# Normalised tiles transposed in pairs and split into two parts on leaving PSUM

**Trace summary.** How to read it: one execution, slowest core, us unless ns; L and a number is a source line. 1 busy time by engine, 2 the same in 40 slices (tenths; PEclk the granted TensorE clock), 3 DMA queues, 4 the chain that set the end, 5 groups by cost and what they waited for, 6 DMA issues and landing times.

```text
span 661.4 us, 10684 instructions
## 1 busy us (share of the span) xinstructions
PE 577.5 (87%) x3268; PEld 395.7 (60%) x3268; DVE 561.0 (85%) x1064; ACT 360.0 (54%) x595; POOL 442.8 (67%) x436
## 2 busy tenths in 40 slices
PE   3777799998999999898999999899999989887865
PEld 2445375756757575666757475676657566555544
DVE  3266789999999999999899999999998999997872
ACT  1545684755646475664647475564647566454230
POOL 6464536769586876859587776958687680917356
PEclk9999999999999999999999999999999999998898
DMA  5741313040323214031322304032231400000000
GB/s 153 207 144 29 116 43 103 17 113 30 87 72 85 74 25 134 0 104 54 87 71 58 100 16 118 25 87 71 71 88 32 127 3 14 1 16 1 16 17 16
DMA packets 32889, 43.42 MB, mean 66 GB/s; under 512 B 24423, under 2 KB 24679, under 8 KB 32871
## 3 DMA queue, kind: packets, MB, share of 16 engines
q0 software_dynamic: 10240, 37.76, 19.9%
q1 hardware_dynamic: 22630, 5.43, 3.5%
HBM read 38.98 MB, written 4.19 MB: 65 GB/s over the span
## 4 chain that ended last, share of the span: by engine, by line
POOL 31%; PE 25%; issue 20%; DVE 19%; ACT 3%; DMA 2%; POOLq 1%; DVEq 0%
POOL window L419 15%; PE bank L1002 5%; POOL add L446 4%; POOL add L448 4%; DVE scaled L736 4%; POOL rstd L435 3%; PE bank L1050 3%; PE bank L972 3%; PE bank L948 3%; PE bank L982 2%; DVE normed L739 2%; POOL key_lo L461 2%; DVE normed L738 2%; PE bank L1091 2%; DVE query_lo L713 2%
## 5 line engine op out<-in xcount | busy, mean ns | idle before, releaser
L419 POOL DMA_INDIRECT window<-in_emb,start x128 | 140.7, 1100 | 41.7 <-issue 39.7
L1002 PE MATMUL bank<-down_hi,act_hi 128*128 128x512 f32 x256 | 108.7, 425 | 22.8 <-DVE picked L751 22.2
L435 POOL TENSOR_TENSOR rstd<-variance,minus_half 128x8 f32<-128x8 f32 x32 | 53.9, 1686 | 96.7 <-DVE variance L730 96.7
L501 ACT ACTIVATE window_t<-bank 128x512 f32<-128x512 f32 (+1 forms) x156 | 87.4, 594 | 33.5 <-PE bank L972 33.4
L1002 PE MATMUL bank<-down_hi,act_lo 128*128 128x512 f32 x256 | 101.9, 398 | 0.0
L1002 PE MATMUL bank<-down_lo,act_hi 128*128 128x512 f32 x256 | 101.7, 397 | 0.0
L972 PE MATMUL bank<-ident,window 128*128 128x128 f32 (+1 forms) x640 | 93.3, 279 | 6.7 <-DMA window<-in_emb,start 3.7
L751 DVE TENSOR_TENSOR picked<-bank,weight 128x512 f32<-128x512 f32 x128 | 86.7, 688 | 12.5 <-PE bank L1002 7.8
L446 POOL TENSOR_TENSOR add<-picked 128x512 f32<-128x512 f32 x64 | 88.4, 1381 | 7.9 <-DVE picked L751 7.9
L972 PEld LDWEIGHTS bank<-ident,window 128*128 128x128 f32 (+1 forms) x640 | 75.8, 144 | 21.7 <-DMA window<-in_emb,start 4.4
L1002 PEld LDWEIGHTS bank<-down_hi,act_hi 128*128 128x128 f32 x256 | 48.5, 190 | 53.0 <-issue 38.4
(11 more groups left out here) (148 smaller groups left out, 1165.7 us busy)
## 6 DMA issues: line engine op xcount, KB each, us to landing
out_h<-result SPq DMA_DIRECT2D x16, 256.0 KB
window<-in_emb,start POOLq DMA_INDIRECT x128, 3.9
picked<-in_wd SPq DMA_DIRECT2D x2, 256.0 KB
picked<-in_bd SPq DMA_DIRECT2D x16, 2.0 KB
picked<-in_conv_w SPq DMA_DIRECT2D x1, 144.0 KB
conv_wt<-in_conv_w SPq DMA_DIRECT2D x1, 128.0 KB
picked<-in_w SPq DMA_DIRECT2D x2, 64.0 KB
x_rows<-in_x SPq DMA_DIRECT2D x1, 64.0 KB, 1.9
```

What stands on the lines that cost most here:

```text
L419: eng.indirect_dma_start(out=window[:, t, 0:WINDOW], out_offset=None, in_=emb, in_offset=bass.IndirectOffsetOnAxis(ap=start8[:, t:t + 1], ...
L435: G.tensor_tensor(rstd[s][:, :], variance[s][:, :], minus_half[:, :], ALU.pow)\
L501: S.activation(window_t[0:rows, k, half * HALF:(half + 1) * HALF], bank[BANK_OF[job]][0:rows, :], ACT.Copy).then_inc(free[BANK_OF[job]], 1)
L1002: last = T.matmul(bank[b][:, :], a[:, k, cols], w[:, k, :], start=(k == 0 and n == 0), stop=(k == 1 and n == 2))
```

**Starting point.**

- time, median of 3 (lowest, highest): 665.26 us (664.68, 666.9)
- profiled execution, span: 661.4 us
- TensorE (PE) busy: 577.5 us, 87%
- VectorE (DVE) busy: 561.0 us, 85%
- GpSimd (POOL) busy: 442.8 us, 67%
- ScalarE (ACT) busy: 360.0 us, 54%
- chain that ended last: POOL 31%, PE 25%, issue 20%, DVE 19%, ACT 3%

**Reference program.**

```python
h = tok(x)                    # gather 9 embedding rows per token, 576 -> 64
h = h + attn(layernorm(h))
h = h + ffn(layernorm(h))

# attn: encode(z, w1, w2) = tanh(tanh(z @ w1.T + b1) @ w2.T + b2) * PI    64 -> 64 -> 32
#   kp = encode(z, kw1, kw2);  qp = encode(z, qw1, qw2);  v = z @ vw.T + vb
#   out = sum over phases (cumsum(cos(kp) * v) * cos(qp) + cumsum(sin(kp) * v) * sin(qp)) / sqrt(position * 32)
# ffn: H = gelu(z @ W1 + b1)                                              64 -> 256
#   probs = softmax(H @ Wg + bg);  e = argmax(probs);  out = probs[e] * (H @ Wd[e] + bd[e])
```

**Modification.** A normalised tile is written whole, in float32, and two tiles (s and s+4 of a group) stand side by side in one transpose, so that channels of one half of the tokens are on partitions 0 to 63 and those of the other half on 64 to 127. ScalarE's copy out of PSUM writes the fp32r high part, and VectorE subtracts it from the same bank to write the low part. The first layers of the experts and of the phases take 64-row tiles, one for each half of the tokens, in three products (high by high, high by low weights, low by high). The value weights stand twice on the diagonal of a 128x128 matrix; the values of two tiles come out of three products, summed in PSUM. Parts of the diff that only declare tensors and semaphores, load or split weights are left out.

```diff
@@ -54,10 +54,8 @@
     1: [("window1", 0), ("window3", 0), ("window5", 0), ("window7", 0), ("window9", 0)],
     2: [("retrieved", 2), ("down_bias", 3), ("conv", 0)],
     3: [("retrieved_tok", 2), ("weights_ch", 3), ("conv_tok", 0)],
-    4: [("ffn_in0", 3), ("up0", 3), ("up2", 3), ("attn_in0", 1), ("gate", 3), ("hidden0", 1), ("value0", 1),
-        ("phase_k", 1)],
-    5: [("ffn_in1", 3), ("up1", 3), ("up3", 3), ("attn_in1", 1), ("hidden1", 1), ("gate_tok", 3), ("value1", 1),
-        ("phase_q", 1)],
+    4: [("ffn_in", 3), ("up0", 3), ("up2", 3), ("gate", 3), ("hidden0", 1), ("value", 1), ("phase_k", 1)],
+    5: [("up1", 3), ("up3", 3), ("attn_in", 1), ("hidden1", 1), ("gate_tok", 3), ("phase_q", 1)],
     6: [("scores0_early", 2), ("scores1_early", 2), ("expert0", 3), ("expert2", 3), ("expert4", 3), ("expert6", 3)],
     7: [("scores0_late", 2), ("scores1_late", 2), ("expert1", 3), ("expert3", 3), ("expert5", 3), ("expert7", 3)],
 }
...
@@ -163,10 +162,10 @@
         variance = {s: sb(f"variance{s}", [P, GT]) for s in (1, 2)}
         rstd = {s: sb(f"rstd{s}", [P, GT]) for s in (1, 2)}
         centred = {s: sb(f"centred{s}", [P, GT, D]) for s in (1, 2)}
-        scaled = sb("scaled", [P, GT, D])
-        normed = {s: sb(f"normed{s}", [P, GT, 2, D]) for s in (1, 2)}
-        squares = {s: normed[s][:, :, 0, :] for s in (1, 2)}
-        normed_t = {s: sb(f"normed_t{s}", [P, GT * P], fp32r) for s in (1, 2)}
+        normed = {s: sb(f"normed{s}", [P, GT // 2, 2, D]) for s in (1, 2)}
+        squares = {s: sb(f"squares{s}", [P, GT, D])[:, :, :] for s in (1, 2)}
+        normed_hi = {s: sb(f"normed_hi{s}", [P, HALF], fp32r) for s in (1, 2)}
+        normed_lo = {s: sb(f"normed_lo{s}", [P, HALF], fp32r) for s in (1, 2)}
         hidden = sb("hidden", [P, GT * P])
         turn = {s: sb(f"turn_{s}", [P, HALF]) for s in "kq"}
         folded = {s: sb(f"folded_{s}", [P, HALF]) for s in "kq"}
...
@@ -529,6 +527,11 @@
                     S.activation(tiles_of(h_all, i).rearrange("p (h s) d -> p h s d", h=2), by_half(3),
                                  ACT.Copy).then_inc(free[3], 1)
 
+                def high_part(s, job):
+
+                    wait_full(eng, job, i)
+                    S.activation(normed_hi[s][:, :], bank[BANK_OF[job]][:, :], ACT.Copy).then_inc(normed_hi_ready[s], 1)
+
                 def tanh(half):
                     if features:
                         job = f"hidden{half}"
@@ -550,11 +553,10 @@
                     copy_out(eng, conv_ch[:, :], "conv", i)
                 if ffn:
                     g = i - LAG_FFN
-                    for half in range(2):
-                        copy_out(eng, halves(normed_t[2], half), f"ffn_in{half}", i)
+                    high_part(2, "ffn_in")
                 if ffn:
                     for n in range(4):
-                        half, part = divmod(n, 2)
+                        part, half = divmod(n, 2)
                         job = f"up{n}"
                         if n == 2:
                             later_windows(0, 1)
@@ -565,8 +567,7 @@
                     later_windows(0, 1)
                 later_windows(2)
                 if features:
-                    for half in range(2):
-                        copy_out(eng, halves(normed_t[1], half), f"attn_in{half}", i)
+                    high_part(1, "attn_in")
                 if early(i):
                     copy_residual()
                 if ffn:
...
@@ -728,16 +728,22 @@
                 chain.skip()
                 chain(V.tensor_reduce(sums[s][:, :], squares[s], axis=AX, op=ALU.add))
                 chain(V.tensor_scalar(variance[s][:, :], sums[s][:, :], 1.0 / D, EPS, ALU.mult, ALU.add))
+                chain.end()
 
             def norm_apply(eng, s, g):
 
-                chain = Chain(eng, chain_ln[s], g, LN_STEPS, done=6)
                 eng.wait_ge(rstd_ready[s], g + 1)
-                chain(V.tensor_tensor(scaled[:, :, :], centred[s][:, :, :], over_last(rstd[s][:, :], D), ALU.mult))
-                hi, lo = normed[s][:, :, 0, :], normed[s][:, :, 1, :]
-                chain(V.tensor_copy(hi.bitcast(fp32r), scaled[:, :, :]))
-                V.tensor_tensor(lo, scaled[:, :, :], hi, ALU.subtract).then_inc(normed_ready[s], 1)
-                chain.end()
+                V.tensor_tensor(normed[s][:, :, :, :].rearrange("p s h d -> p h s d"),
+                                centred[s][:, :, :].rearrange("p (h s) d -> p h s d", h=2),
+                                over_last(rstd[s][:, :], D).rearrange("p (h s) d -> p h s d", h=2), ALU.mult)\
+                    .then_inc(normed_ready[s], 1)
+
+            def low_part(eng, s, job, i):
+
+                b = BANK_OF[job]
+                eng.wait_ge(normed_hi_ready[s], i - (LAG_FFN if s == 2 else LAG_FEATURES) + 1)
+                V.tensor_tensor(normed_lo[s][:, :], bank[b][:, :], normed_hi[s][:, :].bitcast(fp32), ALU.subtract)\
+                    .then_inc(free[b], 1)
 
             def expert(eng, t, i):
 
@@ -775,21 +781,13 @@
                 def values():
 
                     if features:
-                        for n in range(2):
-                            job = f"value{n}"
-                            wait_full(eng, job, i)
-
-                            parts = bank[BANK_OF[job]][:, :].rearrange("p (t a d) -> p t a d", t=4, a=2)
-                            four = slice(4 * n, 4 * n + 4)
-                            V.tensor_tensor(value_hi[:, four, :], parts[:, :, 0, :],
-                                            v_b[:, :].unsqueeze(1).broadcast_to([P, 4, D]), ALU.add)\
-                                .then_inc(value_part, 1)
-                            eng.wait_ge(value_part, 2 * (i - LAG_FEATURES) + n + 1)
-                            V.tensor_tensor(value[:, four, :], value_hi[:, four, :], parts[:, :, 1, :], ALU.add)\
-                                .then_inc(free[BANK_OF[job]], 1)
+                        wait_full(eng, "value", i)
+                        V.tensor_tensor(value[:, :, :].rearrange("p (h s) d -> p h s d", h=2), by_half(4),
+                                        v_b[:, :].unsqueeze(1).unsqueeze(1).broadcast_to([P, 2, GT // 2, D]), ALU.add)\
+                            .then_inc(free[4], 1)
 
                 def act_part(ap, n):
-                    half, part = divmod(n, 2)
+                    part, half = divmod(n, 2)
                     return ap[:, part, half * HALF:(half + 1) * HALF]
 
                 def split_high(*which):
@@ -812,6 +810,8 @@
                         wait_full(eng, job, i)
                         V.tensor_copy(window_t[:, n, 0:HALF], bank[BANK_OF[job]][:, :]).then_inc(free[BANK_OF[job]], 1)
                     split_features(i - 1 - LAG_FEATURES)
+                if ffn:
+                    low_part(eng, 2, "ffn_in", i)
                 if attend:
                     mask_scores(0, "early")
                 if runs(i + 1, LAG_CONV):
@@ -829,6 +829,9 @@
                 if attend:
                     mask_scores(0, "late")
                     mask_scores(1, "early")
+                if features:
+                    low_part(eng, 1, "attn_in", i)
+                if attend:
                     mask_scores(1, "late")
                 split_high(0, 1)
                 split_low(0)
@@ -942,11 +945,10 @@
 
             def token_to_channel(src, job, i):
 
-                half = int(job[-1])
                 wait_free(pe, job, i)
                 for s in range(4):
                     last = T.transpose(bank[BANK_OF[job]][:, s * P:(s + 1) * P],
-                                       src[:, 4 * half + s, :, :].rearrange("p a d -> p (a d)"), ident[:, :])
+                                       src[:, s, :, :].rearrange("p h d -> p (h d)"), ident[:, :])
                 last.then_inc(full[BANK_OF[job]], 1)
 
             def channel_to_token(src, job, i):
@@ -984,16 +986,26 @@
                                         start=(k == 0), stop=(k == len(k_rows) - 1))
                 last.then_inc(full[b], 1)
 
-            def two_parts(out_ap, hi, lo, src):
-
-                T.matmul(out_ap, hi, src, start=True, stop=False)
-                return T.matmul(out_ap, lo, src, start=False, stop=True)
+            def from_normed(eng, jobs, s, hi, lo, done, i):
+
+                for job in jobs:
+                    wait_free(eng, job, i)
+                eng.wait_ge(normed_hi_ready[s], done)
+                last = {}
+                for m, (w, x) in enumerate(((hi, normed_hi[s]), (lo, normed_hi[s]), (hi, normed_lo[s]))):
+                    if m == 2:
+                        wait_taken(eng, "ffn_in" if s == 2 else "attn_in", i)
+                    for half, job in enumerate(jobs):
+                        rows = slice(half * D, (half + 1) * D)
+                        last[job] = T.matmul(bank[BANK_OF[job]][:, :], w[rows, :], x[rows, :], start=(m == 0), stop=(m == 2))
+                for job in jobs:
```

(87 more changed lines are left out.)

**Outcome.** The edit cost 3.8% of the run time.

The changed kernel takes 690.89 us (median of 4 runs, 688.85 to 693.26) against 664.97 us: a ratio of 1.0378, 95% interval 1.0343 to 1.0412. It is slower by 26 us, where 27 us less were forecast. The profiled execution after is the slowest of its four (693.26 us), so the two profiled spans (661.4 and 691.1 us) lie 29.7 us apart.

What follows compares the result with a forecast made beforehand. VectorE and TensorE, waiting for each other in a ring, were taken to bound the group: VectorE 2.4 us less, TensorE 1.0 less, floor near 34 us. Expected 1.7 us less a group, 27 us over 16, so 638 us, range 620 to 660.

Steps and rivals of the forecast that it cites:

- VectorE's work falls by 2.4 us a group: VectorE, two normalisations and value additions: casts, subtractions and additions removed, two low parts added; -2.78 - 0.99 + 1.38 us.
- The group is then 1.7 us shorter, because VectorE sets the pace: Steady-state group of eight tiles: 36.1 us expected instead of 37.8, with VectorE busy 34.8 us and TensorE 35.1 before.
- TensorE waits for the low part twice a group: TensorE in each group: new waits for VectorE's low part, named as a point against, with no size in the sum.
- the rival: TensorE alone sets the pace, both low parts (0.69 us each) exposed, 1.0 us saved: 0.35 us a group lost, 671 us; slower 0.12.
- TensorE's work falls by 1.0 us, with the new products taken as a wash, so a floor near 34 us: TensorE per group: eight of sixteen transposes go, 1.0 us off 35.1; 64-row products and new value products cost nothing extra.
- the wait that was named and not priced: Hidden products in each group: both halves now wait for the gate's bank; a point against, given no size.
- Times 16 groups: Whole kernel: 1.7 us less a group over 16 groups, 27 us, so 638 us.
- A bonus at query_lo: VectorE's query_lo subtractions: about 1.2 us less work ahead moves them towards the gather; part of some 3 us possibly back.

**Why the prediction was wrong.**

The main cause of the loss is a new handoff. Once the split moved behind the transposes, TensorE's first layers could finish, and the bank of the transposes come free, only after VectorE had made the low part, and VectorE works its list in order, with other work ahead of it. With those waits taken away, the same products and much the same time on VectorE kept, and the low half of the normalised values left out of the result, the changed kernel took 663.84 us instead of 690.89: 27 us, the whole loss.

That is half of the way to the forecast. Without the waits the kernel was as fast as before, and not 27 us faster. A group took 37.01 us, 0.7 less than before where 1.7 had been forecast, and the opening, up to the first product with the biases of the down projection, was still 9.5 us longer (112.9 against 103.4 us), with the granted clock at 0.5 for 17 us of it against 3.4 before. In the group the miss is TensorE's work: it was busy for 35.3 us, where the forecast counted with 34.1. What made the opening longer without the waits was not taken apart.

Point by point:

- *VectorE's work falls by 2.4 us a group.* Right, and a little more: busy time in one group fell from 34.8 to 31.9 us.
- *The group is then 1.7 us shorter, because VectorE sets the pace.* The premise was right: the kernel before with two casts and two subtractions less a group (2.8 us of VectorE), and TensorE's and ScalarE's programs as they were, took 36.23 us a group instead of 37.74 and 643.96 us in all, close to the 36.1 and 638 us forecast. The conclusion failed with the change's own handoff and products. In the changed kernel the saved time became idle time of VectorE.
- *TensorE waits for the low part twice a group*, named as a point against and left out of the forecast's sum. This is the step that failed, and it cost the 27 us. It was priced as the low part's own 0.69 us, and only in the rival; what counts is also what VectorE does ahead of it. With the experts' low part moved ahead of one expert pick, nothing else, the group took 37.86 us instead of 38.46 and the kernel 678.75 us. With no such wait at all the group took 37.01 us.
- *TensorE's work falls by 1.0 us, with the new products taken as a wash, so a floor near 34 us.* This step failed too. The work rose, from 35.1 to 35.4 us of busy time a group. The halved transposes are real (0.60 us for four, 1.04 for eight), but twelve value products take 1.4 us where eight took 1.0, and leaving four of them out gave 0.4 us a group. Six products on 64 rows took 0.90 us where four on 128 rows took 0.94. With this work in it, a group of 37.74 us could lose some 2.4 us at most, where 3.7 had been assumed; without the waits for low parts TensorE was still idle for 1.7 of the group's 37.0 us, 0.4 of these ahead of the hidden products until ScalarE had emptied the gate's bank, the wait that was named and not priced.
- *Times 16 groups.* The opening was not priced. It has less of other groups' work to cover a wait, and 16.2 of the 29.7 us between the two profiled spans arose in it, before the steady state began. In the second pass the low part stood behind the centring of the next group; made ahead of it, the kernel took 687.82 us. (Some 1.4 to 2.2 of the 16.2 us belong to that one execution: before any low part was made it was later by so much than the profiles of four variants.)
- *Not seen at all: the clock.* In the opening after the change the granted clock was at 0.5, the lower of TensorE's two levels (1.2 of 2.4 GHz), in four stretches, some 30 us together, each begun within a few us of a pause of TensorE (1.76, 3.27, 1.39 and 3.13 us). Two of these pauses, of 3.27 and 3.13 us, are waits for a low part; the first is a wait for a gather, ahead of any low part, and the third one for ScalarE's hidden values. Not every pause is followed by it: behind one of 2.03 us at 64.9 us the clock stayed at 1.00. With TensorE's waits there filled with idle transposes the clock stayed at 1.00 over the whole opening, which ended 10.1 us earlier in the profiles, and the kernel took 684.35 us, 6.5 less. In the steady state the clock was at 0.5 for 3.4 us in four of the eleven steps behind the opening, each time behind the wait of 1.4 us for the low part, and these four steps are the ones that took 1.0 us longer; with the waits gone, or the low part one pick earlier (wait 0.81 us), the clock fell in none of the eleven. The Trainium skill, "TensorE: Matmul & The Clock Gate", Part 1, says that a gate passes fewer clock pulses to the array according to how busy TensorE has been of late, with two levels; the traces agree, with 0.5 and 1.00 in 2 us stretches, and the twelve value products started within 2.41 us at the lower level (51.87 to 54.27) and within 1.28 us at the higher (343.25 to 344.53).
- *A bonus at query_lo.* Hardly: the 32 subtractions took 55.1 us instead of 63.2.

The strongest counter-case, that TensorE sets the pace and both low parts stand exposed (671 us), had the right mechanism and was too cheap: it priced the two low parts, and neither the work ahead of them nor the opening, and it took TensorE's 1.0 us as saved. These effects overlap (some of the pauses behind which the clock falls are the waits), so the single gains don't add up to 26 us. Why the clock fell behind the same wait in four of eleven steps and not in the other seven, the runs don't show.

**What to carry to other kernels.**

When a piece of work moves from ahead of an engine's step to between two of its steps, price the place in the queue that it gets, not its own length: count what the serving engine has in order ahead of it too, and see whether the waiting engine has other work to do meanwhile. Price the opening and the steady state apart, because in the opening fewer groups are there to cover a wait, and a pause of TensorE can be paid twice, once as a wait and once in the clock. An engine's saved busy time is worth only as much as the next engine has slack: here 2.8 us taken off VectorE alone made the group 1.5 us shorter, and TensorE was then busy for 35.2 of 36.2 us.

**What the runs showed of the hardware that was not expected.**

Two products on 64 rows, one on the upper and one on the lower half of the partitions, went through as a pair in 0.23 us (330.87 to 331.10 us), the pitch of one product on 128 rows (0.24, 308.31 to 308.55 before). The step from the one kind to the other was dearer: in the run without the waits the first pair started 0.32 us behind the start of the last product on 128 rows (312.69 to 313.01), and 0.34 us passed to the second pair (313.35), with no wait between them. The Trainium skill, "TensorEngine Tiling (Array Packing)", Key Properties, says that tiles work independently and that a change of tiling mode drains the engine; the trace agrees with the first by the 0.23 us, and the 0.32 and 0.34 us fit the second without showing a drain. (Behind a wait the first pair took 0.31 us, 330.56 to 330.87, but so did a product on 128 rows, with 0.33, 328.19 to 328.52.) Three such pairs stand in the place of four products, and little was gained (0.90 against 0.94 us, the step to them not counted).

A value product with 128 moving columns took 0.11 to 0.12 us from start to start at the higher clock, as long as the 0.12 us of one with 256 columns (a product of the attention's scores before, 309.80 to 309.92), so splitting one wide product into narrower ones was not free.

Short operations on VectorE grew where they now fall beside GpSimd's additions: the mean (128x8) from 188 to 466 ns on average, the copy of the gather's starts from 163 to 871 ns. In the profile after, each of those that began while an addition of expert outputs had more than 0.5 us to go ended 0.03 us behind it: the mean at 325.87 us took 0.82 us and ended at 326.69, the addition at 326.66; the same operation took 0.17 us where GpSimd was idle (113.31). Such a mean stands in VectorE's unbroken work ahead of the experts' low part.
